# The inverse root of the head variances in a vision tower's first attention: eleven VectorE steps, or an addition and a power on GpSimd

### What is the reference?

```python
def _layer_norm(x):
    mean = x.mean(-1, keepdims=True)
    var = ((x - mean) ** 2).mean(-1, keepdims=True)
    return (x - mean) / jnp.sqrt(var + EPS)
...
qkv = x @ qkv_weight.T
...
q = _layer_norm(q) * SCALE
k = _layer_norm(k)
attn = jnp.einsum('bhnd,bhmd->bhnm', q, k)
attn = jax.nn.softmax(attn, axis=-1)
```

### What does the change do?

GpSimd adds 16 x 1e-5 to the 24 sums of squares of a tile and raises them to the power -0.5; VectorE waits for that before it scales. A tile `heps` holds the constant, and the work tile of the Newton rounds is gone. GpSimd does this in its pipeline after the layer-norm root of the same turn.

```diff
-        hwork = a2("hwork", [TT, 2 * H])
+        heps = sb("heps", [TT, 1], scope=blk)
...
+            def head_root(t, u):
+                pool.wait_ge(S["hv_ready"], t + 1)
+                g.tensor_tensor(hvar[u][:], hvar[u][:], view(heps[:], [[0, 2 * H]]), ALU.add).then_inc(S["he_ready"], 1)
+                pool.wait_ge(S["he_ready"], t + 2)
+                if not before(t, 2):
+                    pool.wait_ge(S["qx_ready"], t - 1)
+                g.tensor_tensor(hroot[u][:], hvar[u][:], view(mhalf[:TT], [[0, 2 * H]]), ALU.pow).then_inc(S["hr_ready"], 1)
+
             def roots0(t, u):
                 if has(t + 4):
                     ln_root(0, t + 4, u, mv, rstd)
+                if has(t + 3):
+                    head_root(t + 3, 1 - u)
+            g.memset(heps[:], DH * EPS).then_inc(S["he_ready"], 1)
+            pool.wait_ge(S["he_ready"], 1)
             pipelined(pool, roots0)
...
             def head_norm(t, u):
 
-                n = root(hvar[u][:], hroot[u][:], hwork[u][:], DH * EPS, S["hr_ready"], 11 * t)
+                dve.wait_ge(S["hr_ready"], t + 1)
                 v.tensor_tensor(qkp[u][:, :, 0:DH], view(qk_ps, [[DH, 2 * H], [1, DH]]), view(hroot[u][:], [[1, 2 * H], [0, DH]]),
                                 ALU.mult).then_inc(S["qx_ready"], 1)
 
             def head_squares(t, u):
                 dve.wait_ge(S["sq_ready"], t + 1)
                 v.tensor_reduce(hvar[u][:], view(se[u][:], [[DH, 2 * H], [1, DH]]), AX.X, ALU.add).then_inc(S["hv_ready"], 1)
-                dve.wait_ge(S["hv_ready"], t + 1)
```

More of the change, by code:

```diff
@@ L252, in build @@
         out_done = sem("out_done")
-        names = ("quant_in mx_ones kcp_ready ke_ready blk_const cw vz_clear hr_ready exp1_ready wc wt_in moe_in ms_small attn_par quant_pool quant_dve ln_raw ln_stat ln_eps ln_rstd ln_norm xT_tr xT_evac "
+        names = ("quant_in mx_ones kcp_ready ke_ready blk_const cw vz_clear hr_ready he_ready exp1_ready wc wt_in moe_in ms_small attn_par quant_pool quant_dve ln_raw ln_stat ln_eps ln_rstd ln_norm xT_tr xT_evac "
                  "qk_ready v_ready v_evac sq_ready hv_ready "
```

### What did one profiled run look like?

One profiled execution on the slowest core, in us unless ns is written; L12 is line 12 of the kernel. 1 busy time (PEld: TensorE's weight loads), 2 busy tenths in 40 slices (PEclk: granted clock), 3 DMA queues, 4 the chain that ended last, 5 costly groups with the idle time before them and its releaser, 6 DMA issues.

```text
span 1111.4 us, 20472 instructions
## 1 busy us (share of the span) xinstructions
PE 932.0 (84%) x7316; PEld 714.0 (64%) x7317; DVE 601.5 (54%) x1434; ACT 425.6 (38%) x834; POOL 158.3 (14%) x217
## 2 busy tenths in 40 slices
PE   2797999999999999998799954569888985439998
PEld 2674777777777777776476632357766763439997
DVE  4576455555555555553488867735666565303332
ACT  1352345454444444441244425624344432102221
POOL 0009100000000000000111024421212111231111
PEclk9998599999999999999599976665788775559999
DMA  6000000000000000120131000002222220031110
GB/s 167 20 14 13 9 5 12 12 12 12 12 12 12 12 12 28 53 124 2 38 141 67 29 28 27 28 10 33 38 32 37 32 38 5 24 98 41 58 49 14
DMA packets 53434, 39.29 MB, mean 35 GB/s; under 512 B 46120, under 2 KB 49782, under 8 KB 52994
## 3 DMA queue, kind: packets, MB, share of 16 engines
q1 hardware_dynamic: 51411, 34.92, 11.5%
q0 software_dynamic: 1984, 3.85, 1.2%
HBM read 30.84 MB, written 12.56 MB: 39 GB/s over the span
## 4 chain that ended last, share of the span: by engine, by line
PE 67%; DVE 16%; issue 5%; DMA 5%; ACT 3%; POOL 2%; SPq 1%; DVEq 0%; POOLq 0%; ACTq 0%
PE psum L568 15%; PE psum L559 9%; PE psum L605 8%; PE psum L902 5%; PE psum L653 4%; PE psum L913 4%; PE psum L526 3%; DMA rel_scratch<-se 3%; PE psum L537 2%; PE psum L802 2%; PE psum L814 2%; PE psum L659 1%; POOL slots_in L502 1%; PE psum L669 1%; PE psum L545 1%
## 5 line engine op out<-in xcount | busy, mean ns | idle before, releaser
L568 PE MATMUL psum<-wmapT,hpix 111*96 111x400 f32 x512 | 198.6, 520 | 0.0
L949 ACT ACTIVATE wmapT<-psum 111x400 f32<-111x400 f32 x256 | 132.2, 516 | 107.8 <-PE psum L559 107.8
L559 PEld LDWEIGHTS psum<-ident,wmap 100*111 100x111 f32 x1024 | 146.9, 192 | 27.2 <-DVE wmap L1181 10.9
L1181 DVE TENSOR_TENSOR wmap<-tent 100x441 f32<-100x441 f32 x256 | 156.0, 652 | 14.3 <-PE psum L559 4.5
L559 PE MATMUL psum<-ident,wmap 100*111 100x100 f32 x1024 | 151.8, 276 | 9.9 <-DVE wmap L1181 9.5
L605 PE MATMUL psum<-wdcn,samp 96*104 96x192 f32 x512 | 128.4, 344 | 4.6 <-DVE samp L1187 4.6
L568 PEld LDWEIGHTS psum<-wmapT,hpix 111*96 111x96 f32 x512 | 77.1, 166 | 59.2 <-issue 54.5
L1187 DVE COPY samp<-psum 96x400 f32<-96x400 f32 x64 | 36.5, 571 | 95.4 <-PE psum L568 95.4
L605 PEld LDWEIGHTS psum<-wdcn,samp 96*104 96x104 f32 x512 | 72.5, 178 | 7.7 <-DVE samp L1187 7.6
L653 PE MATMUL psum<-wqkv,xT 97*104 97x384 f32 (+1 forms) x128 | 62.8, 623 | 0.9 <-ACT xT L970 0.9
L1107 ACT ACTIVATE hT<-psum 128x768 f32<-128x768 f32 x20 | 16.2, 812 | 114.7 <-PE psum L902 114.7
(11 more groups left out here) (222 smaller groups left out, 1481.6 us busy)
## 6 DMA issues: line engine op xcount, KB each, us to landing
xcol<-in_xcol SPq DMA_DIRECT2D x32, 166.5 KB, 2.9
w<-in_e_w SPq DMA_DIRECT2D x1, 4656.0 KB
w<-in_e_w SPq DMA_DIRECT2D x1, 4608.0 KB
rel_scratch<-se SPq DMA_DIRECT2D x16, 248.6 KB
slots_in<-in_empty SPq DMA_DIRECT2D x1, 3860.0 KB
xg<-slots_in SPq DMA_DIRECT2D x20, 193.0 KB, 2.4
rel<-rel_scratch SPq DMA_DIRECT2D x64, 31.7 KB
wdcn<-in_dcn_w SPq DMA_DIRECT2D x1, 1152.0 KB
```

The lines of the kernel that those rows point to most:

```text
L559: m = nc.tensor.transpose(bank[k % 2][:PK, j * TP:(j + 1) * TP], wmap[k % 4][:, j * PK:(j + 1) * PK], ident[:TP, :TP])
L568: m = mm(samp_ps[b % 2][:C1, 0:TAPS * POS], hpix[u][:, b, k, :], wmapT[u][:, k, b, :, :], start=(k == 0), stop=(k == NK - 1))
L949: nc.scalar.activation(view(wmapT[u][:], [[TAPS * POS, NK * IPT], [1, POS]], k * POS), view(bank[k % 2][:PK, 0:1], [[POS, NK * IPT], [1, P ...
L1181: v.tensor_tensor(view(wmap[k % 4][:], [[G1, G1], [1, G1]]), view(tent[:, k, :], [[1, G1], [0, G1]]), view(tent[:, TAPS + k, :], [[0, G1], ...
```

### What were the times without the change?

| | before |
|---|---|
| median of 3 runs | 1117.59 us (1115.12 to 1119.2) |
| profiled execution, its own time | 1113.21 us |
| its span | 1111.4 us |
| TensorE matmuls busy | 932.0 us (84%) |
| VectorE busy | 601.5 us (54%) |
| ScalarE busy | 425.6 us (38%) |
| GpSimd busy | 158.3 us (14%) |
| first attention, 580 to 600 us: TensorE, VectorE, ScalarE, GpSimd busy | 17.99, 17.21, 9.38, 2.22 us of 20 |
| granted TensorE clock there; 520 to 540; 540 to 560 us | 1.00; 0.67; 0.74 |

### What did the forecast say?

The first attention's loop, 4.2 us plus the power's 1.3, was to fall below TensorE's 6.15 us: 8 us from twelve steady turns plus 2 while the pipeline fills, 10 off 1117.6. Predicted 1108 us, range 1102 to 1142.

### What happened to the run time?

Change in run time: +3.6%.

The changed kernel took 1157.04 us (median of 4 runs, 1151.04 to 1162.24) against 1116.36 us for the kernel before (4 runs, 1114.81 to 1119.2): a ratio of 1.036, 95% interval 1.03 to 1.0419. The profiled execution took 1154.75 us, its span is 1153.0 us.

What follows compares the result with a forecast made beforehand.

Steps and rivals of the forecast that it cites:

- What bounds the stage: First attention's steady turn: TensorE's own 6.15 us of work bounds it while the 24-column power takes up to about 1.95 us.
- the break-even: First attention's steady turn: nothing is won once the 24-column power on GpSimd takes 2.6 us.
- P: Time of GpSimd's 24-column power in the first attention's loop, estimated at 1.3 us, most of the one-column time being start-up.
- strongest case for the other side: First attention: power of 4 us from a large cost per column, turn 8.2 us, kernel about 1142 us; slower given 0.36.
- The worse price: GpSimd's power in the first attention: a price per column near 0.36 us would make the kernel slower than about 1142 us.

### Why was the prediction wrong?

**The main cause.** One GpSimd power of 104 x 24 numbers takes 4.18 us. It stands on the one loop that sets the pace of the first attention, in place of 2.38 us of VectorE steps. The kernel went from 1116.36 to 1157.04 us; with the power alone replaced by a multiplication on the same engine, behind the same waits (which leaves the root out), it took 1101.98 us, faster than the kernel before, which took 1114.69 us beside it.

**What bounds the stage, and the break-even: right.** The forecast was 1108 us, a gain of 10. The prediction read the loop that a tile's queries and keys go round as 4.2 us plus the time P of the 24-column power, against 6.15 us of TensorE work in a turn, and put the point where nothing is won at P = 2.6 us. With the full clock held by spare matmuls, a turn at P = 4.18 measured 8.45 us, so the constant is 4.27. With the multiplication the turn was 6.08 us and TensorE waited no more. With a power of 12 columns and a multiplication of the other 12, together 2.5 us, the turn was 6.72 us and the kernel took 1115.81 us, level with the 1114.69 us of the kernel before.

**The term that was mis-sized: P.** This is the step that failed. P was set to 1.3 us, on the guess that most of the 0.55 us of the one-column power is start-up. Powers of 1, 12 and 24 columns took 0.547, 2.289 and 4.177 us, which is 0.39 us once and 0.157 us for each column. So the guess held, and P did not follow from it: 1.3 us for 24 columns also needs a price of (1.3 - 0.55) / 23 = 0.03 us per column, for which no measurement stood, and the real one is five times that. A row of one width could not tell the start from the price per column. The prediction's strongest case for the other side, a large price per column with P = 4 us, was what happened to the power. The worse price that it also named, near the 0.36 us by which the one-column power exceeds the addition, was too high by a factor of more than two.

The Trainium skill, "GPSIMD Engine Reference", section "Elementwise — side-by-side cycle accounting", gives about 2.6 cycles per element for an addition of two tensors, which at the 1.2 GHz of its example would be about 2.2 ns per column, an estimate. The trace has 190 ns for one column and 225 for 24, or 1.5 ns per column; the measurement decides, and the power at 157 ns per column is some hundred times that, so a price of the addition says nothing about the power.

**What the adverse case left out: the clock.** With P = 4 us the prediction came to 1142 us, still 15 us short. At a kept clock the longer loop explains about 28 us: 8.45 - 6.83 = 1.62 us in each of some 13 steady turns, and 10.19 - 8.01 = 2.2 us (from one scaling to the next) in each of three while the pipeline fills. The rest is TensorE's clock. Before, TensorE waited 0.68 us in a turn and was granted 1.00 of full speed from 560 to 640 us; now it waits up to 2.29 us and was granted 0.57 from 560 to 580 us and 0.84 to 0.91 later. Two stretches pay for it. From 561.13 us on, one whole turn and more than half of the next ran at the lower level, although TensorE waited for nothing between the two; they lasted 11.37 and 10.18 us, which is 4.7 us more than two turns of 8.45. In the eleven turns after that, those behind a wait of 0.94 to 1.42 us took 8.45 us, and those behind a wait of 1.66 to 2.29 us took 8.76 to 9.86: together 98.92 us, 6.0 more than eleven of 8.45. The four matmuls that make queries and keys, which are on the same loop, took up to 2.58 us in place of 1.29.

That the clock is a cause was shown by a run: twelve spare transposes a turn inside that wait, which cut its idle part to 1.09 us, brought the clock to 1.00 and the time to 1144.41 us. So about 12.6 us of the 41 were the clock (11.5 by the ratios to the kernel before, 14.8 us of this stage in the two traces), and 1142 was a fair price for the rest.

The Trainium skill, "TensorE: Matmul & The Clock Gate", section "HAM oscillation — how this bites in real kernels", describes a loop in which every wait for a DMA sends TensorE back to its lower level and the work behind it starts slow. The waits here are for VectorE and shorter, and this trace agrees in part: behind a wait of 2.29 us the four matmuls took 2.58 us, behind one of 1.42 us they took 1.31.

**What was rightly left out.** Hand-overs to GpSimd do no harm in themselves: they were there with the multiplication, at 1101.98 us. Nor does a VectorE that stands idle for the roots: with the power of 12 columns it did so for 2.4 us in each tile, and the kernel was level with the one before. Nor did a busy GpSimd hamper VectorE here: with the same power beside the old steps and its result unread, the kernel took 1112.37 us (ratio 0.9974, 0.9947 to 1.0002), and the VectorE step beneath it kept its 182 ns.

**What stays open.** The spare transposes change both the idle time and the amount of TensorE's work in a turn, so the runs do not tell which of the two keeps the clock; nor why it stayed low through a turn that had no wait at its end, from 561 us on. Why a one-column power took up to 1087 ns in the feed-forward was not tested. It was not tried to split the 24 powers between GpSimd and VectorE.

### What carries over to other kernels?

Replacing many small steps by one instruction pays only if the one is shorter on the path, and an instruction timed at a single width does not tell its price at another: measure two widths (here 1 and 12 columns give 24 to within 1%), beside the work that it will run beside. Write the loop as a constant plus the new term, and the break-even tells what to measure before anything is built. Where a longer wait falls on TensorE, price the adverse case with a lower clock too, as the matmuls on the same loop slow down with it.

### What did the runs show of the hardware?

- GpSimd's power has a flat price per column: in the first attention 0.547, 2.289 and 4.177 us for 1, 12 and 24 columns of 104 partitions. Those of 12 and 24 columns were the same within 7 ns over sixteen executions, and that of 24 was the same on a constant tile with VectorE's root steps beside it. In the feed-forward a one-column power took 0.549 to 1.087 us. The addition of 24 columns took 0.225 us.
- The granted clock was 1.00 with waits of 0.68 us in a turn of 6.83 us, or 1.09 us in one of 8.45. With waits of 0.94 to 2.29 us in turns of 8.45 to 9.86 us it was 0.84 to 0.91 over windows of 20 us. From 560 to 580 us, behind the filling of the pipeline, it was 0.57 with a single wait, of 1.51 us.
- Useless work made the kernel faster: twelve spare transposes in each turn took 12.6 us off. Beside a loop that cannot be shortened this is a way to keep the clock, though here it recovers less than a third of a loss that is better not made.
